# A residual on GpSimd, a chain behind the last maximum and fewer fills: one decoder layer on one Trainium2 core

## Chip, cores and metric

The kernel runs on one core of a Trainium2 chip. The metric is the device time of one execution in microseconds (us). The engines are TensorE (PE; its weight loads are PEld), VectorE (DVE), ScalarE (ACT), GpSimd (POOL) and SyncE (SP, which only issues transfers here). They run their own instruction lists and meet at semaphores.

## What is computed

Two batches of 256 tokens with 128 channels pass through three residual blocks, each followed by a layer norm. Block 1 reduces to this: a router scores every token, the upper half by rank is kept, and a kept token gets the token at the mirrored position added. Block 2 is cross attention with 16 heads of 8 channels over 512 context rows. Block 3 is a mixture of 8 experts (top 2 by sigmoid) and a shared one, 9 feed-forward passes per batch.

```python
x = _layernorm(x + _L0_attn_ref(x, ...))        # output.at[topk_index].set(x[l - 1 - topk_index])
x = _layernorm(x + _L0_xattn_ref(x, ctx, ...))  # softmax(q k^T * scale) v, then @ Wo + bo
x = _layernorm(x + _L0_ffn_ref(x, ...))         # shared + sum_e cw[..., e] * expert_e(x)
```

## The kernel before

Everything is in fp32. Products that need accuracy at speed are split into a high and a low fp32r part (`wg_hi`/`wg_lo`, `x2t_hi`/`x2t_lo`, `k_hi`/`k_lo`, `q_hi`/`q_lo`).

After a prologue (loads, router ranks of batch 0, layer norm of batch 0 by a formula that needs no rank, K and V projections) TensorE's list is one loop over steps n of 0 to 57, written out by hand. Steps 0 to 31 each hold `scores(n)` (L1004): queries by keys of four heads, two 128x512 tiles into one of two PSUM rings. VectorE takes their row maximum (L869, signal `maxima`); scores(n) waits for maximum n - 2. Every fourth step, at `max_step(g)` = 4g + 5, GpSimd splits the group's 16 maxima into two parts (`max_parts`, L326) and TensorE adds them to the queries (`max_rows`, L1063); ScalarE copies the result to `q_max`. From step 6 on, a unit u = n - 6 or n - 7 is computed a second time, transposed and with the maximum subtracted (`scores_t`, L1048), ScalarE takes its exponential (`exps`, L483), and eight steps behind step n, `p_v` (L1075) multiplies the probabilities by V, with a column of ones that gives the denominator.

`scores_t`, `max_rows` and all smaller pieces share three PSUM banks, `e_bank`. `e_ring` (L67) lists their order; `take_slot` (L1029) lets a piece wait until the piece three places ahead in this order has been read.

The smaller pieces are placed by two tables. `SIDE` (L57) says in which step a K or Q selection runs (`k0`, `k1`: one group's keys spread to a band layout; `q0`, `q1s`: the queries; `x1T`, `q1`: transposes and Q projection of batch 1). In `side` (L1180), each K selection has a matmul of ones ahead of it, `keep_busy(dst, 1)`, whose result nobody reads (here called a fill). In steps 6 to 8 two more fills follow the unit. `CHAIN_AT` (L64) says after which step's `p_v` batch 0's chain has its stations: output transposes (oT), transposes of the divided heads (hT), the output projection (attn), transposes of x2 (x2T), the expert router. Between two stations VectorE works: `divide` (L739), `copy_ht` (L764), `attn_out` with statistics (L753), `normalize` (L619), `split_x2t` (L768). In VectorE's list `divide(0)` stands behind maximum 28 and `copy_ht` behind maximum 30. GpSimd takes the power -0.5 of the variance (`power`, L297).

Steps 36 to 39 also hold the first gate and up products of the experts (`EARLY_UP`, L39). From step 40 on every step is one feed-forward pass: gate and up of pass f + 2 (L1157), down of pass f (L1174), while batch 1's chain is woven in.

Batch 1's first block runs beside steps 0 to 9: ranks on VectorE behind maximum 3 (`rank_rows`), `kept_rows(1)` and `residual_1(1)` behind maximum 4 (L663, L668), statistics behind maximum 5, the power on GpSimd behind `max_parts(0)`, the normalization on ScalarE in step 9 (`normalize_x1`, L457).

At the end the last pass gives the rows of two tiles, `finish_1` (L845) their statistics, GpSimd the power; then VectorE normalizes tile 2 (`out_of`, L858; stored by SP's queue) and GpSimd tile 3 (L370 to L373; stored by ACT's queue, L590).

Of the kernel before, what the change touches and what calls it, by code (L numbers as in the profile page):

```python
# [7 lines left out]
ALU = mybir.AluOpType  # L8
# [3 lines left out]
P = 128  # L12
# [5 lines left out]
KEEP = T // 2  # L18
# [17 lines left out]
E_BANKS = 3  # L36
FIRST_EXPERT = UNITS + PV_LAG

EARLY_UP = {36: ("gate", 0), 37: ("up", 0), 38: ("gate", 1), 39: ("up", 1)}  # L39
STEPS = FIRST_EXPERT + B * FFNS  # L40

LATE = 3
# [6 lines left out]
def unit_of(n):  # L49
# [5 lines left out]


SIDE = {0: (("k0", 1),), 1: (("k0", 2), ("q0", 1)), 2: (("k0", 3), ("q0", 2)), 3: (("k1", 0), ("q0", 3)),  # L57
        4: (("k1", 1), ("k1", 2)), 5: (("k1", 3),), 10: (("x1T", 1),), 11: (("q1", 0),), 13: (("q1s", 0),), 14: (("q1s", 1),)}

FILLED = (6, 7, 8)  # L60


CHAIN = ("oT", "hT", "attn", "x2T", "router")
CHAIN_AT = ((28, 30, 32, 35, 36), tuple(FIRST_EXPERT + f for f in (1, 2, 3, 5, 6)))  # L64


def e_ring():  # L67
# [22 lines left out]
def decoder_layer(nc, x_rows, x_flip, row_router, ctx_t, wq_bq, wk_bk, wv, wo_wr, bv_bo_br, w_gate, w_up, w_down, out):  # L90
    ctx = ExitStack()
    with ctx:
# [120 lines left out]
        q_full, q_hi_ready, q_lo_ready, q_sel_full, q_band_ready = (  # L213
            sem(n) for n in ("q_full", "q_hi_ready", "q_lo_ready", "q_sel_full", "q_band_ready"))
        x1T_full, x1t_ready = sem("x1T_full"), sem("x1t_ready")
        shift_ready = sem("shift_ready")
        scores_full, maxima = sem("scores_full"), sem("maxima")

        slot_full, slot_act = sem("slot_full"), sem("slot_act")
# [51 lines left out]
        def _(pool):  # L271
# [34 lines left out]
            pool.wait_ge(x1_ready, 1)  # L306
            nc.gpsimd.tensor_copy(ident_r[:, :], ident[:, :]).then_inc(ident_r_ready, 1)
            nc.gpsimd.memset(max_wide[:, :, :, :, :].bitcast(F32), 0.0).then_inc(wide_blank, 1)
            def residual_2():
                pool.wait_ge(ld["bias"], 16)  # L310
                for b in range(B):
                    pool.wait_ge(x1_ready, b + 1)
                    for t in range(TT * b, TT * b + TT):
                        last = nc.gpsimd.tensor_tensor(x1_bo[:, t, :], x1[:, t, :], bo_sb, ALU.add)
                    last.then_inc(x1_bo_ready, 1)
# [22 lines left out]
            for g in range(B * SETS):  # L338
                max_parts(g)
                if g == 0:  # L340
                    power(1, TT).then_inc(rstd_ready, 1)
                    pool.wait_ge(rstd_ready, 1)
                    nc.gpsimd.tensor_tensor(shift[:, :], neg_mean[:, :], rstd[:, TT:2 * TT], ALU.mult).then_inc(shift_ready, 1)
                    link(nc.gpsimd.memset(earlier8[:, :, :, :], 1.0))
                    nc.gpsimd.affine_select(out=earlier8[:, :, :, :], in_=earlier8[:, :, :, :], compare_op=ALU.is_gt, fill=0.0,
                                            base=0, pattern=[[0, TT], [1, EXPERTS], [-1, EXPERTS]],
                                            channel_multiplier=0).then_inc(earlier8_ready, 1)
                if g == 1:
                    residual_2()
                for i in range(done, min(2 * FFNS, done + (0, 3, 3, 3, 3, 3, 3, 0)[g])):  # L350
                    split_weights(i)
                    done = i + 1
            power(2, 0).then_inc(rstd_ready, 1)
            for f in range(B * FFNS):
# [11 lines left out]
                if m:  # L366
                    pool.wait_ge(added, m)
                x2_b = x2[:, TT * b:TT * b + TT, :].rearrange("p t d -> p (t d)")
                nc.gpsimd.tensor_tensor(x2_b, x2_b, scaled[:, m % 2, :], ALU.add).then_inc(added, 1)  # L369
            pool.wait_ge(rstd_ready, 5)  # L370
            last = B * TT - 1
            nc.gpsimd.tensor_scalar(out_sb[:, last, :], pre_ln[:, last, :], moments[:, last, 0:1], rstd[:, last:last + 1],
                                    ALU.subtract, ALU.mult).then_inc(last_ready, 1)  # L373

        @block.scalar
        def _(act):
# [174 lines left out]
            for n in range(FIRST_EXPERT):  # L551
                if n in (17, 25, 33):
                    copy_o((n - 17) // 8)
                if unit_of(n) is not None:
                    exps(unit_of(n))
                if n == 0:
                    spread_weights()
                for item in SIDE.get(n, ()):
                    if item[0] == "x1T":
                        copy_x1t(1)  # L560
                    elif item[0] == "q1":
                        q_hi_of(1)
                    else:
                        empty(item)
                if n == 9:
                    normalize_x1()
                if n == 37:
                    tanh_of(0)
                if n == 38:
                    exp_logits(0)  # L570
                for g in range(B * SETS):
                    if n == max_step(g):
                        q_max_of(g)
            copy_o(3)
            tanh_of(1)
            for f in range(B * FFNS):
# [16 lines left out]
        def _(dve):  # L593
# [66 lines left out]
                                                          op1=ALU.is_gt, accum_out=rank[:, lo + t:lo + t + 1])  # L660
                last.then_inc(rank_done, 1)

            def kept_rows(b):  # L663
                lo = TT * b
                dve.wait_ge(rank_done, b + 1)
                link(nc.vector.tensor_scalar(kept[:, lo:lo + TT], rank[:, lo:lo + TT], KEEP - 0.5, None, ALU.is_lt))

            def residual_1(b):  # L668
                dve.wait_ge(ld[f"flip{b}"], 16)
                for t in range(TT * b, TT * b + TT):  # L670
                    last = nc.vector.scalar_tensor_tensor(out=pre_ln[:, t, :], in0=flip_sb[:, t, :], scalar=kept[:, t:t + 1],
                                                          in1=x_sb[:, t, :], op0=ALU.mult, op1=ALU.add)
                link(last)
# [40 lines left out]
            rank_rows(0)  # L714
            dve.wait_ge(rstd_2_ready, 1)
            nc.vector.tensor_copy(moments_2[:, :, :, 1], var_eps_2[:, :, :])
            kept_rows(0)
            link(nc.vector.tensor_tensor(apart[:, :, :], moments_2[:, 1, :, :], moments_2[:, 0, :, :], ALU.subtract))
            for t in range(TT):
                nc.vector.scalar_tensor_tensor(out=picked[:, t, :], in0=apart[:, t, :], scalar=kept[:, t:t + 1],  # L720
                                               in1=moments_2[:, 0, t, :], op0=ALU.mult, op1=ALU.add)
            residual_1(0)
            for t in range(TT):
                last = nc.vector.tensor_scalar(x1[:, t, :], pre_ln[:, t, :], picked[:, t, 0:1], picked[:, t, 1:2],
                                               ALU.subtract, ALU.mult)
# [129 lines left out]
                link(nc.vector.bn_aggr(moments[:, z, :], stats[:, z, :]))  # L855
                nc.vector.tensor_scalar(var_eps[:, a:], moments[:, a:, 1], EPS, None, ALU.add).then_inc(var_ready, 1)

            def out_of(t, n, k):  # L858

                dve.wait_ge(rstd_ready, k + 1)  # L860
                for t in range(t, t + n):
                    last = nc.vector.tensor_scalar(out_sb[:, t, :], pre_ln[:, t, :], moments[:, t, 0:1], rstd[:, t:t + 1],
                                                   ALU.subtract, ALU.mult)
                last.then_inc(out_ready, 1)

            for n in range(STEPS_ATT):
                g, t, jp = n // 4, n // 2 % 2, n % 2
                dve.wait_ge(scores_full, n + 1)
                nc.vector.tensor_reduce(neg_max[:, g, t, 2 * jp:2 * jp + 2], ring[n % 2][:, :, :], AX.X,  # L869
                                        ALU.max, negate=True).then_inc(maxima, 1)  # L870
                if n == 0:
                    q_lo_of(0)
                if n == 3:
                    rank_rows(1)
                if n == 4:
                    kept_rows(1)
                    residual_1(1)
                if n == 5:
                    statistics_of(pre_ln, TT)
                    variance_of(TT, neg=True)  # L880
                if n == 11:
                    q_lo_of(1)
                if n == CHAIN_AT[0][0]:
                    divide(0)
                if n == CHAIN_AT[0][1]:
                    dve.wait_ge(ld["bv"], 16)
                    copy_ht()
            attn_out(0)
            normalize(x2, pre_ln, 0, 1, x2_ready)
            split_x2t()  # L890
# [6 lines left out]
            for f in range(B * FFNS):  # L897
# [17 lines left out]
                if f == FFNS - 1:  # L915
                    finish_0()
                if f == FFNS:
                    out_of(0, TT, 3)
            add_late()
            finish_1()  # L920
            out_of(TT, 1, 4)

        @block.tensor
        def _(pe):
# [104 lines left out]
            def take_slot(item):  # L1029
# [6 lines left out]
                elif i == 2:  # L1036
                    pe.wait_ge(q_lo_ready, 1)
                else:
                    kind = SLOTS[i - E_BANKS][0]
                    if kind in BY_ACT:  # L1040
                        pe.wait_ge(slot_act, taken_by_act(SLOTS[i - E_BANKS]))
                    else:
                        freed, times = {"q1": (q_lo_ready, 2), "oT": (h_ready, 1), "hT": (ht_ready, 1), "attn": (attn_ready, 1),
                                        "x2T": (x2t_hi_ready, 1), "router": (logits_ready, 1)}[kind]
                        pe.wait_ge(freed, times)
                return slot_bank(item)

# [129 lines left out]
                        last.then_inc(first_rows_full, 1)  # L1177
                last.then_inc(y_full, 1)

            def side(item):  # L1180
                kind, i = item
                dst = take_slot(item)
                if kind in ("k0", "k1"):
                    keep_busy(dst, 1)
                    last = k_select_into(dst[:, :], int(kind == "k1"), i)
                elif kind == "q0":
                    last = q_select_into(dst[:, 0:T], 0, i)
# [10 lines left out]
            for n in range(STEPS):  # L1198
# [2 lines left out]
                if unit_of(n) is not None:  # L1201
                    scores_t(unit_of(n))
                for item in SIDE.get(n, ()):
                    side(item)
                if n == 2:

                    pe.wait_ge(v_ready, 2)
# [7 lines left out]
                        pe.wait_ge(rank_done, 2)  # L1215
                    keep_busy(o_bank, 2)
                if n == FIRST_EXPERT - 1:
                    up(*EARLY_UP[n])
                v = n - PV_LAG
                if 0 <= v < UNITS and v % 2:  # L1220
                    p_v(v // 2, 0)
# [4 lines left out]
                        if n == at:  # L1226
                            kind(0)
                if n in EARLY_UP and n < FIRST_EXPERT - 1:
                    up(*EARLY_UP[n])
                if n >= FIRST_EXPERT:  # L1230
                    f = n - FIRST_EXPERT
                    if f + 2 < B * FFNS:
# [45 lines left out]
```

## Time and profile before

| | us |
|---|---|
| median of three timed runs | 124.64 (124.60 to 124.68) |
| profiled execution | 124.81 |
| its span, first to last instruction | 123.0 |
| PE busy | 113.9 |
| DVE busy | 93.9 |
| ACT busy | 73.4 |
| POOL busy | 46.2 |
| granted TensorE clock, mean | 0.996 of 2.4 GHz |

Busy times are those of the profiled execution. The 1.8 us between its time and its span lie before the first and after the last instruction. Matmuls are pipelined: the ends of their records are modelled and overlap the next one's start, so the start of a piece and its share of the chain of work say more than its duration.

### The profile page before, as it was taken

Reading aid. Unit: us, or ns where it says so; the run is one execution under the profiler, and the core shown is the slowest. Engines: PE = TensorE matmul, PEld = TensorE weight load, DVE = VectorE, ACT = ScalarE, POOL = GpSimd, SP = SyncE. Lnnn points to the kernel's source line nnn. Section 1 sums busy time; section 2 is a strip of 40 time slices with the busy share of each in tenths; the row PEclk is TensorE's granted clock in tenths of the full one; section 3 lists DMA queues with packets and bytes.
Section 4 is the critical chain, followed back from the end, with each engine's and each line's share of the span. In section 5 each row is a group of like instructions: output and inputs, shape, how many; then the busy total and the mean of one; then the engine's idle time right before and its main releaser. Section 6 shows DMA issues by size and latency. Waiting matters only on the chain.

```text
span 123.0 us, 2700 instructions
## 1 busy us (share of the span) xinstructions
PE 113.9 (93%) x988; PEld 87.0 (71%) x988; DVE 93.9 (76%) x203; ACT 73.4 (60%) x161; POOL 46.2 (38%) x97
## 2 busy tenths in 40 slices
PE   5996999989999999998999999999999999999920
PEld 5965766766465555545554657999999999999910
DVE  7598598999795988989863428876896699966671
ACT  0295585578977988987689473544365515535200
POOL 7723001045985669586512000222434304422213
PEclk9999999999999999999999999999999999999998
DMA  2899920000000000000000000000000000100001
GB/s 42 243 424 376 423 118 5 0 0 0 0 8 0 0 3 5 0 0 5 0 0 0 5 0 0 0 0 5 0 0 0 5 5 0 43 0 0 5 0 43
DMA packets 2877, 5.43 MB, mean 44 GB/s; under 512 B 432, under 2 KB 2224, under 8 KB 2480
## 3 DMA queue, kind: packets, MB, share of 16 engines
q1 hardware_dynamic: 1568, 4.26, 9.4%
q10 hardware_dynamic: 1296, 0.99, 2.6%
q8 instruction: 8, 0.13, 0.5%
q14 instruction: 5, 0.04, 0.1%
HBM read 4.99 MB, written 0.26 MB: 43 GB/s over the span
## 4 chain that ended last, share of the span: by engine, by line
PE 80%; DVE 8%; DMA 4%; issue 2%; ACT 2%; POOL 1%; POOLq 1%; DVEq 0%
PE ring L1157 22%; PE o_bank L1083 14%; PE e_bank L1174 12%; PE ring L1025 9%; PE e_bank L1059 7%; DMA x_sb<-x_rows_dram 4%; PE e_bank L928 2%; PE e_bank L1068 2%; PE o_bank L928 2%; PE e_bank L946 1%; PE e_bank L945 1%; PE e_bank L1071 1%; DVE x L822 1%; PE e_bank L1120 1%; PE e_bank L982 1%
## 5 line engine op out<-in xcount | busy, mean ns | idle before, releaser
L869 DVE TENSOR_REDUCE neg_max<-ring 128x2 f32<-128x1024 f32 x32 | 38.4, 1222 | 4.9 <-PE ring L1025 4.5
L490 ACT ACTIVATE probs<-e_bank 128x512 f32<-128x512 f32 x64 | 34.4, 595 | 9.3 <-PE e_bank L1059 8.7
L369 POOL TENSOR_TENSOR x<-x,scaled 128x256 f32<-128x256 f32 x14 | 10.4, 743 | 31.4 <-ACT scaled L534 17.9
L1083 PE MATMUL o_bank<-probs,v_aug 128*32 128x256 f32 x256 | 20.2, 391 | 0.0
L1059 PE MATMUL e_bank<-q_max,k_band 32*128 32x256 f32 x128 | 18.8, 325 | 0.3 <-ACT q_max L481 0.3
L1174 PE MATMUL e_bank<-wd_sb,ctx_sb 128*128 128x128 f32 x140 | 18.3, 274 | 0.0
L810 DVE SCALAR_TENSOR_TENSOR silu<-tanh_sb,ring 128x512 f32<-128x512 f32 x18 | 12.3, 685 | 7.2 <-ACT tanh_sb L518 6.9
L1174 PEld LDWEIGHTS e_bank<-wd_sb,ctx_sb 128*128 128x128 f32 x140 | 17.0, 191 | 0.0
L1025 PE MATMUL ring<-k_band,q_band 32*128 32x512 f32 x64 | 16.0, 494 | 0.0
L818 DVE TENSOR_TENSOR ctx_sb<-ring,silu 128x512 f32<-128x512 f32 x18 | 12.4, 692 | 3.7 <-PE e_bank L1174 3.3
L534 ACT ACTIVATE scaled<-e_bank,weight 128x128 f32<-128x128 f32 x24 | 7.5, 364 | 11.8 <-PE e_bank L1174 11.8
L1059 PEld LDWEIGHTS e_bank<-q_max,k_band 32*128 32x128 f32 x128 | 12.6, 183 | 2.6 <-issue 1.0
L518 ACT ACTIVATE tanh_sb<-ring 128x512 f32<-128x512 f32 x18 | 10.8, 601 | 4.7 <-PE ring L1157 4.2
L1025 PEld LDWEIGHTS ring<-k_band,q_band 32*128 32x128 f32 x64 | 5.9, 181 | 10.3 <-issue 8.9
L1157 PE MATMUL ring<-x2t_hi,wg_hi 128*128 128x256 f32 x36 | 11.7, 325 | 0.0
L928 PE MATMUL e_bank<-all_one 128*128 128x128 f32 x46 | 9.4, 358 | 1.3 <-DVE all_one L627 1.3
L1157 PE MATMUL ring<-x2t_hi,wu_hi 128*128 128x256 f32 x36 | 10.3, 285 | 0.0
L1157 PE MATMUL ring<-x2t_hi,wu_lo 128*128 128x256 f32 x36 | 10.2, 282 | 0.0
L1157 PE MATMUL ring<-x2t_lo,wg_hi 128*128 128x256 f32 x36 | 10.2, 282 | 0.0
L1157 PE MATMUL ring<-x2t_lo,wu_hi 128*128 128x256 f32 x36 | 10.1, 281 | 0.0
L1157 PE MATMUL ring<-x2t_hi,wg_lo 128*128 128x256 f32 x36 | 10.1, 281 | 0.0
L928 PEld LDWEIGHTS e_bank<-all_one 128*128 128x128 f32 x46 | 8.0, 257 | 2.8 <-DVE all_one L627 1.3
(173 smaller groups left out, 197.2 us busy)
## 6 DMA issues: line engine op xcount, KB each, us to landing
wg_sb<-w_gate_dram SPq DMA_DIRECT2D x1, 1152.0 KB, 9.4
wu_sb<-w_up_dram SPq DMA_DIRECT2D x1, 1152.0 KB, 11.7
wd_sb<-w_down_dram SPq DMA_DIRECT2D x1, 1152.0 KB, 14.0
ctx_sb<-ctx_t_dram ACTq DMA_DIRECT2D x2, 256.0 KB, 5.7
flip_sb<-x_flip_dram SPq DMA_DIRECT2D x2, 128.0 KB, 5.2
x_sb<-x_rows_dram ACTq DMA_DIRECT2D x1, 128.0 KB, 4.3
x_sb<-x_rows_dram SPq DMA_DIRECT2D x1, 128.0 KB, 5.6
out_dram<-x SPq DMA_DIRECT2D x1, 128.0 KB, 1.9
```

What stands on the lines that cost most here:

```text
L369: nc.gpsimd.tensor_tensor(x2_b, x2_b, scaled[:, m % 2, :], ALU.add).then_inc(added, 1)
L490: nc.scalar.activation(probs[:, w % 3, 2 * jp + half, :, :], src[:, :].rearrange("p (c t) -> p c t", c=2), ACT.Exp, scale=SCALE).then_inc( ...
L518: nc.scalar.activation(tanh_sb[:, f % 2, :], g_bank[f % 2], ACT.Tanh, scale=0.5).then_inc(tanh_done, 1)
L810: nc.vector.scalar_tensor_tensor(out=silu2[:, f % 2, :], in0=tanh_sb[:, f % 2, :], scalar=1.0, in1=g_bank[f % 2], op0=ALU.add, op1=ALU.mul ...
L818: nc.vector.tensor_tensor(hidden[:, f % 2, :, :].rearrange("p c t -> p (c t)"), u_bank[f % 2], silu2[:, f % 2, :], ALU.mult).then_inc(hidd ...
L869: nc.vector.tensor_reduce(neg_max[:, g, t, 2 * jp:2 * jp + 2], ring[n % 2][:, :, :], AX.X, ALU.max, negate=True).then_inc(maxima, 1)
L928: nc.tensor.matmul(dst[:, 0:P], all_one[:, 0:P], all_one[:, 0:P], start=True, stop=True)
L1025: last = nc.tensor.matmul(dst[:, jj, :], q_band[band, b, s, P * t:P * t + P], k_band[band, b, s, :], start=True, stop=True, tile_position= ...
L1059: last = nc.tensor.matmul(dst[:, T * cc:T * cc + T], k_band[band, b, s, P * c:P * c + P], q_max[band, g % 2, :], start=True, stop=True, ti ...
L1083: last = nc.tensor.matmul(o_bank[32 * j:32 * j + 32, 0:T], v_aug[:, b, 2 * cp + cc, 4 * I_OF[s] + j, :], probs[:, w % 3, j, cc, :], start= ...
L1157: last = nc.tensor.matmul(dst[f % 2][:, T * c:T * c + T], w[:, e, P * c:P * c + P], x[:, b, :], start=(k == 0), stop=(k == 2))
L1174: last = nc.tensor.matmul(rows_of(f, t), hidden[:, f % 2, c, P * t:P * t + P], wd_sb[:, e, c, :], start=(c == 0), stop=(c == IC - 1))
```

## The change

- Batch 1's residual of the first block (`kept`, a multiply and an add over both tiles) is formed by GpSimd, behind `max_parts(0)`; VectorE waits for `residual_ready` ahead of the statistics behind maximum 5.
- The chain of batch 0 moves from steps 28, 30, 32, 35, 36 to 31, 32, 33, 35, 37. On VectorE `divide(0)` and `copy_ht` stand behind all 32 maxima. ScalarE's exponential of batch 0's logits stands behind the last unit. The bank of x2T is free once `x2t_ready` is signalled, no longer at `x2t_hi_ready`.
- The Q selections of batch 1 move from steps 13 and 14 to 14 and 18.
- `side` gets the step and runs the fill ahead of a K selection only for n > 3.
- VectorE normalizes both last tiles, one signal each.
- `EARLY_UP` holds tuples of pieces, with the same pieces in the same steps.

```diff
-EARLY_UP = {36: ("gate", 0), 37: ("up", 0), 38: ("gate", 1), 39: ("up", 1)}
+EARLY_UP = {36: (("gate", 0),), 37: (("up", 0),), 38: (("gate", 1),), 39: (("up", 1),)}
...
-        4: (("k1", 1), ("k1", 2)), 5: (("k1", 3),), 10: (("x1T", 1),), 11: (("q1", 0),), 13: (("q1s", 0),), 14: (("q1s", 1),)}
+        4: (("k1", 1), ("k1", 2)), 5: (("k1", 3),), 10: (("x1T", 1),), 11: (("q1", 0),), 14: (("q1s", 0),),
+        18: (("q1s", 1),)}
...
-CHAIN_AT = ((28, 30, 32, 35, 36), tuple(FIRST_EXPERT + f for f in (1, 2, 3, 5, 6)))
+CHAIN_AT = ((31, 32, 33, 35, 37), tuple(FIRST_EXPERT + f for f in (1, 2, 3, 5, 6)))
...
+            def residual_1():
+
+                pool.wait_ge(rank_done, 2)
+                link(nc.gpsimd.tensor_scalar(kept[:, TT:2 * TT], rank[:, TT:2 * TT], KEEP - 0.5, None, ALU.is_lt))
+                pool.wait_ge(ld["flip1"], 16)
+                link(nc.gpsimd.tensor_tensor(pre_ln[:, TT:, :], flip_sb[:, TT:, :],
+                                             kept[:, TT:2 * TT].unsqueeze(2).to_broadcast([P, TT, D]), ALU.mult))
+                pool.wait_ge(ld["x1"], 16)
+                nc.gpsimd.tensor_tensor(pre_ln[:, TT:, :], pre_ln[:, TT:, :], x_sb[:, TT:, :], ALU.add).then_inc(residual_ready, 1)
...
                 if g == 0:
+                    residual_1()
                     power(1, TT).then_inc(rstd_ready, 1)
...
-            pool.wait_ge(rstd_ready, 5)
-            last = B * TT - 1
-            nc.gpsimd.tensor_scalar(out_sb[:, last, :], pre_ln[:, last, :], moments[:, last, 0:1], rstd[:, last:last + 1],
-                                    ALU.subtract, ALU.mult).then_inc(last_ready, 1)
...
-                if n == 38:
-                    exp_logits(0)
...
+            exp_logits(0)
             copy_o(3)
             tanh_of(1)
...
-                if n == 4:
-                    kept_rows(1)
-                    residual_1(1)
                 if n == 5:
+                    dve.wait_ge(residual_ready, 1)
                     statistics_of(pre_ln, TT)
                     variance_of(TT, neg=True)
                 if n == 11:
                     q_lo_of(1)
-                if n == CHAIN_AT[0][0]:
-                    divide(0)
-                if n == CHAIN_AT[0][1]:
-                    dve.wait_ge(ld["bv"], 16)
-                    copy_ht()
+            divide(0)
+            dve.wait_ge(ld["bv"], 16)
+            copy_ht()
             attn_out(0)
...
-            out_of(TT, 1, 4)
+            out_of((TT,), 4, out_ready)
+            out_of((TT + 1,), 4, last_ready)
...
-                                        "x2T": (x2t_hi_ready, 1), "router": (logits_ready, 1)}[kind]
+                                        "x2T": (x2t_ready, 1), "router": (logits_ready, 1)}[kind]
...
                 if kind in ("k0", "k1"):
-                    keep_busy(dst, 1)
+                    if n > 3:
+                        keep_busy(dst, 1)
```

## Rows read from the trace of the kernel before

**Rows 1.** Page: busy time of each engine, and VectorE's costliest group
```profile
PE 113.9 (93%) x988; PEld 87.0 (71%) x988; DVE 93.9 (76%) x203; ACT 73.4 (60%) x161; POOL 46.2 (38%) x97
...
L869 DVE TENSOR_REDUCE neg_max<-ring 128x2 f32<-128x1024 f32 x32 | 38.4, 1222 | 4.9 <-PE ring L1025 4.5
```

**Rows 2.** Busy time by stretch: us, PE, PEld, DVE, ACT, POOL, granted clock, DMA
```profile
14.60:24.90 10.30, 10.30 (x54) 6.83 (x53) 9.00 (x16) 7.06 (x16) 0.41 (x2) 1.00 0.17 68
...
41.40:55.37 13.97, 13.97 (x168) 7.51 (x164) 12.98 (x12) 12.72 (x27) 10.48 (x23) 1.00 0.01 2
55.37:76.25 20.88, 20.09 (x206) 12.03 (x202) 13.11 (x31) 13.93 (x29) 4.74 (x11) 1.00 0.01 2
76.25:116.40 40.15, 40.15 (x349) 39.92 (x345) 30.98 (x70) 19.57 (x48) 11.79 (x16) 1.00 0.02 5
```

**Rows 3.** Chain of work that ended last, front: start us, us, what
```profile
14.70 0.42 PE ring L1025
15.12 0.42 PE e_bank L928 x2
15.55 0.23 PE e_bank L945
```

**Rows 4.** VectorE's timeline of the front: start us, us, line, idle before
```profile
15.17 1.23 DVE L869 TENSOR_REDUCE neg_max<-ring 128x2 f32<-128x1024 f32 x1 [0.57 <-PE ring L1025]
16.32 0.48 DVE L684 SCALAR_TENSOR_TENSOR q_lo<-e_bank,wqb_sb,q_hi 128x256 fp32r<-128x256 f32 x1
...
19.81 1.23 DVE L869 TENSOR_REDUCE neg_max<-ring 128x2 f32<-128x1024 f32 x1 [0.55 <-PE ring L1025]
20.95 0.47 DVE L658 SCALAR_TENSOR_TENSOR junk<-o_bank,rw,later 128x256 f32<-128x256 f32 x1
...
23.09 0.61 DVE L671 SCALAR_TENSOR_TENSOR pre_ln<-flip_sb,kept,x_sb 128x128 f32<-128x128 f32 x2
```

**Rows 5.** ScalarE's timeline of the front
```profile
18.92 0.69 ACT L418 ACTIVATE k_band<-e_bank,one_rows 128x512 fp32r<-128x512 f32 x1 [0.61 <-PE e_bank L946]
...
25.78 1.09 ACT L490 ACTIVATE probs<-e_bank 128x512 f32<-128x512 f32 x2 [0.59 <-PE e_bank L1059]
```

**Rows 6.** GpSimd's timeline, 20 to 33 us
```profile
21.10 0.20 POOL L334 CAST max_wide<-neg_max 128x8 fp32r<-128x8 f32 x1 [8.79 <-DVE neg_max L869]
...
28.68 0.87 POOL L314 TENSOR_TENSOR x_bo<-x,bias_sb 128x128 f32<-128x128 f32 x2
...
31.60 0.73 POOL L324 TENSOR_TENSOR wg_lo<-wg_sb,wg_hi 128x256 fp32r<-128x256 f32 x1
```

**Rows 7.** Busy time of PE in steps 13 and 14: us, busy, clock, DMA, GB/s
```profile
34.77:37.43 2.66, 2.50 (x25) 1.00 0.03 9
37.43:39.12 1.69, 1.69 (x24) 1.00 0.00 0
```

**Rows 8.** Chain of work that ended last, steps 28 to 32
```profile
56.68 0.60 PE e_bank L1103 x4
...
63.09 0.66 PE e_bank L1120 x4
```

**Rows 9.** TensorE's timeline, steps 29 and 36
```profile
58.24 0.39 PE L1068 MATMUL e_bank<-q_band,ident_r 128*128 128x256 f32 x1 [0.53 <-DVE h_rows L749]
...
69.38 0.58 PE L1139 MATMUL e_bank<-wor_sb,x2t 128*128 128x8 f32 x4 [0.20 <-DVE x2t L775]
```

**Rows 10.** VectorE's timeline, normalization of x2
```profile
66.02 0.60 DVE L622 TENSOR_SCALAR x<-pre_ln,moments,rstd 128x128 f32<-128x128 f32 x2 [0.82 <-POOL rstd L299]
```

**Rows 11.** Timeline of the tail, all engines
```profile
120.08 0.35 DVE L862 TENSOR_SCALAR x<-pre_ln,moments,rstd 128x128 f32<-128x128 f32 x1 [0.82 <-POOL rstd L299]
120.15 0.87 POOL L372 TENSOR_SCALAR x<-pre_ln,moments,rstd 128x128 f32<-128x128 f32 x1
...
121.06 0.35 ACTq L590 DMA_DIRECT2D out_dram<-x  x1
```

**Rows 12.** TensorE's timeline ahead of the front
```profile
11.54 0.44 PE L973 MATMUL e_bank<-ident,x 128*128 128x128 f32 x2 [0.85 <-DVE x L724]
```

More of the change, by code:

```diff
@@ L215, in decoder_layer @@
         x1T_full, x1t_ready = sem("x1T_full"), sem("x1t_ready")
-        shift_ready = sem("shift_ready")
+        residual_ready, shift_ready = sem("residual_ready"), sem("shift_ready")
         scores_full, maxima = sem("scores_full"), sem("maxima")
@@ L661, in rank_rows, with kept_rows, residual_1 @@
                 last.then_inc(rank_done, 1)
[L663 to L670, printed above, removed]
+            def kept_rows():
+                dve.wait_ge(rank_done, 1)
+                link(nc.vector.tensor_scalar(kept[:, 0:TT], rank[:, 0:TT], KEEP - 0.5, None, ALU.is_lt))
+            def residual_1():
+                for t in range(TT):
                     last = nc.vector.scalar_tensor_tensor(out=pre_ln[:, t, :], in0=flip_sb[:, t, :], scalar=kept[:, t:t + 1],
@@ L716, in _ @@
             nc.vector.tensor_copy(moments_2[:, :, :, 1], var_eps_2[:, :, :])
-            kept_rows(0)
+            kept_rows()
             link(nc.vector.tensor_tensor(apart[:, :, :], moments_2[:, 1, :, :], moments_2[:, 0, :, :], ALU.subtract))
@@ L721, in _ @@
                                                in1=moments_2[:, 0, t, :], op0=ALU.mult, op1=ALU.add)
-            residual_1(0)
+            residual_1()
             for t in range(TT):
@@ L856, in finish_1, with out_of @@
                 nc.vector.tensor_scalar(var_eps[:, a:], moments[:, a:, 1], EPS, None, ALU.add).then_inc(var_ready, 1)
-            def out_of(t, n, k):
+            def out_of(tiles, k, signal):
                 dve.wait_ge(rstd_ready, k + 1)
-                for t in range(t, t + n):
+                for t in tiles:
                     last = nc.vector.tensor_scalar(out_sb[:, t, :], pre_ln[:, t, :], moments[:, t, 0:1], rstd[:, t:t + 1],
                                                    ALU.subtract, ALU.mult)
-                last.then_inc(out_ready, 1)
+                last.then_inc(signal, 1)
             for n in range(STEPS_ATT):
@@ L917, in _ @@
                 if f == FFNS:
-                    out_of(0, TT, 3)
+                    out_of(range(TT), 3, out_ready)
             add_late()
             finish_1()
-            out_of(TT, 1, 4)
+            out_of((TT,), 4, out_ready)
+            out_of((TT + 1,), 4, last_ready)
         @block.tensor
@@ L1178, in down, with side @@
                 last.then_inc(y_full, 1)
-            def side(item):
+            def side(n, item):
                 kind, i = item
@@ L1203, in _ @@
                 for item in SIDE.get(n, ()):
-                    side(item)
+                    side(n, item)
                 if n == 2:
@@ L1217, in _ @@
                 if n == FIRST_EXPERT - 1:
-                    up(*EARLY_UP[n])
+                    for part in EARLY_UP[n]:
+                        up(*part)
                 v = n - PV_LAG
@@ L1228, in _ @@
                 if n in EARLY_UP and n < FIRST_EXPERT - 1:
-                    up(*EARLY_UP[n])
+                    for part in EARLY_UP[n]:
+                        up(*part)
                 if n >= FIRST_EXPERT:
```

## The prediction

> **What bounds the kernel now.** The page first: TensorE (PE) is busy for 93% of the span; the next engine, VectorE (DVE), spends most of its time in 32 maxima of 1.22 us [rows 1]. Busy time is an average, so I cut the span at TensorE's steps n [rows 2]: steps 0 to 5 (14.6 to 24.9) and steps 17 to 27 (41.4 to 55.4), where TensorE has no gap; steps 28 to 39 (55.4 to 76.25), where 0.8 us are idle; and from 76.25 to 116.4 the experts, 40.15 of 40.15 us busy. TensorE works its list in order, so what the change takes out of this list, or out of its waits, comes off the end, unless another engine is nearly as late. The experts are not touched. The forecast is therefore a sum over four places: the front, steps 13 to 18, the chain of batch 0, and the tail. The profiled execution took 124.81 us (span 123.0 and 1.8 around it); the three timed runs have a median of 124.64. I sum against 124.81 and take the 0.17 off.
>
> **Part 1, the front: four fills fewer.** On TensorE a front step is one scores piece (0.42), one fill (0.42) and one K selection (two of 0.23) [rows 3], from step 1 on a Q selection (0.24) too. `side` now leaves the fill out for n of 0 to 3, so four go (at 15.12 and three like it): 4 x 0.42 = 1.68 us. What is late next? In step 0 the K selection ends at 15.5 and scores(1) follows at once. In step 1 the K selection ends at about 16.4, and the first Q selection needs VectorE's `q_lo`, which runs from 16.32 for 0.48 behind the first maximum [rows 4]. TensorE waits until 16.8: 0.40 given back. Step 2 then starts at 17.05 and ends, with the row transposes, at 18.4; step 3 ends at 19.53, where scores(4) began at 20.81. Gain 1.28.
> Is VectorE then the bound? Maximum 1 starts at 16.7, and one comes every 1.15 us (15.17 to 16.32 [rows 4]): maxima 1 to 3 end at 20.15. The two rank instructions (from 20.95 now, 0.40 apart [rows 4]) take 0.8, so maximum 4 runs from 20.95 to 22.1. scores(4) waits for maximum 2 (19.0), scores(5), at 21.55, for maximum 3 (20.15): no wait. ScalarE's K copies (0.69, with 0.61 idle before one [rows 5]) fit too. From step 4 to the first exponentials everything keeps its distances. Part 1 is -1.28. Bounds: -1.68 with no wait, -0.8 with half a microsecond of further waits; I take the worked value, since its one wait comes from rows.
>
> **Part 2, GpSimd forms batch 1's residual.** VectorE loses `kept` and two fused instructions (0.61 together [rows 4]), some 0.85 us with their links. They lay beside TensorE's work, so this alone pays nothing: had they stayed, the maximum of step 6 would still end 0.15 before scores(8), due at 26.35, asks for it. GpSimd gets `kept` (nearest row the small cast, 0.20) and a multiply and an add of 128x256, which the trace doesn't show there: nearest row 0.73 each, upper bound two 128x128 adds, 0.87 [rows 6]. It waits for the ranks (20.95 in the new count) and is done at 21.05 + 0.20 + 0.08 + 0.73 + 0.08 + 0.73 = 22.9, or 23.15 by the upper bound. The new wait stands on VectorE after maximum 5, at 23.25, so it costs nothing by 0.1 to 0.35; if it were late by x, queued behind it are the statistics and the maximum of step 6, with 1.0 us between that and scores(8). Queued behind the residual on GpSimd are the power for `rstd`, which waits for those statistics anyway, and the split weights, needed in step 36. Cost 0, bounds 0 to +0.2.
> GpSimd's row is 0.73 for 128x256, VectorE's 0.61 for the same elements fused [rows 4, 6]. The Trainium skill, GPSIMD Engine Reference, section 3.1, measured a GpSimd add at 1.96 times VectorE's time, which speaks against this move: by estimate two passes would take 2.4 us and `residual_ready` would come near 23.7, 0.4 after VectorE asks. The 1.0 us behind maximum 6 would swallow that too.
>
> **Part 3, batch 1's Q selection moves from steps 13 and 14 to 14 and 18.** Step 13 takes 2.66 us, step 14 1.69, TensorE's busy time in them 2.50 and 1.69 [rows 7]. Steps 17 to 27 take 13.97 for 11 [rows 2]: 1.27 each, 1.53 with max rows and 1.25, 1.05, 1.24 without. Without its selection step 13 is such a 1.53, and its unit still waits 0.24 for ScalarE: 1.78, so -0.88. Step 14 keeps one selection. Step 18 gets one: 1.69 - 1.05 = +0.64, of which 0.09 falls into a 0.19 wait for ScalarE that this step has already: +0.55. More isn't covered, since ScalarE is itself busy for 12.7 of 13.97 us there [rows 2] and gets a copy of about 0.6. Sum -0.33; bounds -0.7 (all hidden in waits) and +0.2 (ScalarE late throughout steps 17 to 20).
>
> **Part 4, batch 0's chain behind the last maximum.** Now: output transposes, 0.60, in step 28 [rows 8]; in step 29 the max rows wait 0.53 for the bank that `divide` frees; the router waits 0.20, 0.26 with its load, for x2's last copy [rows 9]. After: steps 28, 29, 30 cost 1.24, 1.53, 1.25, so step 31 begins at 59.39 on the old scale and ends with the transposes at 61.04. VectorE has maximum 31 behind it at about 61.05, so `divide` starts at once and takes the 0.96 of before (57.28 to 58.24 [rows 8, 9]), to 62.0. Step 32 (1.06 and the h transposes, 0.37) ends at 62.47; the copy of `ht`, 0.48, holds the max rows of step 33 for 0.1; step 33 with attn (0.66) ends at 64.66, where step 32 ended at 63.75 [rows 8]. From there to x2 take 2.87 (63.75 to the end of two normalizations at 66.62 [rows 8, 10]), so x2 is there at 67.55. Over it lie now only steps 34 and 35 (2.2), no longer step 33: a new wait of 0.7 ahead of the x2 transposes, which end at 68.0, as before (67.99). The stall removed in step 29 is given back there. What is left is the router, a step later with x2's copy long done: -0.26. The logits' exponent moves behind the last unit on ScalarE; routing then ends 21.2 us after step 28 begins, before the tanh that VectorE needs next (21.5): hidden. Taking x2T's bank at `x2t_ready` costs nothing (69.24 against 69.95). Bounds: -0.7, if the serial part shrinks, and +0.5, if ScalarE or VectorE enter step 31 half a microsecond late.
>
> **Part 5, the tail.** GpSimd's last tile takes 0.87 from 120.15, and its store is issued at 121.06; VectorE's tile starts at 120.08 [rows 11], and two on VectorE take 0.60 [rows 10]. So the second is ready at 120.68 and its store goes at 120.72: -0.34, with the landing as before; bounds -0.25 and -0.38. `EARLY_UP` as tuples keeps the order: 0.
>
> Sum: -1.28 + 0 - 0.33 - 0.26 - 0.34 = -2.21. 124.81 - 2.21 = 122.60, less 0.17: **122.4 us**.
>
> **Rivals.**
> (a) The fills stood in a shadow: VectorE or ScalarE sets the front's pace, and only the 0.4 of step 0 comes off. For it: VectorE would have no gap from 15.2 to 23.3. Against: today it idles 0.55 ahead of maximum 3 [rows 4], and ScalarE 0.61 ahead of a copy [rows 5]. Gain 0.4 + 0.33 + 0.26 + 0.34 = 1.3: 123.3.
> (b) The chain is dearer: everything from maximum 31 to x2 is serial, 6.5 us over five short steps, so each delay in it shows in full; the x2 transposes wait 1.5 instead of 0.7. Against: each link is from a row. 0.8 more: 123.2.
> (c) Slower than before, by the clock. The fills keep TensorE busy; today the granted clock is 1.00 of 2.4 GHz in every stretch to 116.4 [rows 2], in spite of an idle 0.85 us at 11.5 [rows 12]. If it fell to 1.2 GHz over steps 1 to 3, their 2.9 us of work would take 5.8: 122.4 + 2.9 = 125.3; the sign turns once more than 2.2 us of TensorE's work run at the low level. Against: the idle that I find there is 0.4 us, less than what the clock bore. The Trainium skill, TensorE: Matmul & The Clock Gate, Part 1, states that the clock is halved after the engine idles and comes back once it has been kept busy; by that rule taking fills out is a risk exactly here, and the 0.85 us above, which left the clock alone, speaks for a small one.
> (d) Parts 3 and 4 come near their lower bounds, 0.7 less in all: 121.7.
>
> **How the numbers follow.** Forecast 0.62, (a) 0.13, (b) 0.12, (d) 0.06, (c) 0.05, and 0.02 for losses that cancel the gain. "Same" is within 0.2%, 0.25 us, about what a measurement of this kernel can tell from no change. Forecast, (a), (b) and (d) are all faster: faster 0.93, same 0.02, slower 0.05. The range takes in (a) and (b) with their own spread and reaches almost to (d): 121.8 to 123.6.
>
> **What would show it.** Scores of step 4 near 19.5, one wait of 0.4 for `q_lo`, the first exponentials (25.78 before [rows 5]) near 24.5, VectorE without a gap from 15.2 to 24; step 13 0.9 shorter, step 18 0.55 longer; no wait for `h_rows` in step 29, one of about 0.7 ahead of the x2 transposes, none ahead of the router; the last store issued about 0.3 after the one before it. Wrong would be a granted clock under 1.00 before 60 us, VectorE waiting for GpSimd after maximum 5, or more than 1.2 us of waiting for x2.

## The result and the profile after

The changed kernel takes 124.02 us (median, 123.87 to 124.30) beside 124.62 for the kernel before on the same chip: ratio 0.9955, 95% interval 0.9942 to 0.9968. It is faster by 0.6 us, where 2.2 were forecast; 124.02 lies outside the range of 121.8 to 123.6. The profiled execution took 124.00 against 124.81, 0.81 less. The ratios and their intervals leave out executions in a slower state, the medians and ranges do not. Step 0 starts up to 0.5 us apart in the profiled executions of this document (14.34 to 14.82), so below I count from the start of step 0 and between steps.

The page of the changed kernel, the lines that answer to [rows 1]:

```profile
PE 113.0 (92%) x980; PEld 85.8 (70%) x980; DVE 93.5 (77%) x201; ACT 73.5 (60%) x161; POOL 46.9 (38%) x99
...
L875 DVE TENSOR_REDUCE neg_max<-ring 128x2 f32<-128x1024 f32 x32 | 38.4, 1222 | 5.0 <-PE ring L1028 4.8
```

Busy time by stretch, columns as in [rows 2], cut at the same steps: steps 17 to 27, 28 to 39, and the experts.

```profile
40.23:54.86 14.63, 14.63 (x172) 8.12 (x169) 12.96 (x12) 13.18 (x28) 10.49 (x23) 1.00 0.00 1
54.86:75.81 20.95, 20.06 (x207) 12.05 (x203) 13.18 (x31) 13.90 (x29) 4.75 (x11) 1.00 0.01 2
75.81:115.97 40.16, 40.16 (x349) 39.95 (x345) 30.97 (x70) 19.61 (x48) 11.78 (x16) 1.00 0.02 5
```

The experts are unchanged, 40.16 for 40.15, and the granted clock stayed 1.00. Steps 17 to 27 took 0.66 more (14.63 for 13.97), steps 28 to 39 0.07 more (20.95 for 20.88), where I had forecast 0.26 less.

The front, in the chain of work that ended last (start us, us, what), answers to [rows 3]:

```profile
15.14 0.43 PE e_bank L948
15.58 0.23 PE e_bank L949
15.81 0.43 PE ring L1028 x2
...
16.90 0.05 issue
16.95 0.36 PE e_bank L953
...
20.73 0.42 PE e_bank L931 x2
21.15 0.24 PE e_bank L948
```

L948 is the first half of a K selection, L931 a fill. Behind a fill that half has a share of 0.24 (21.15); with the fill gone, behind the scores, it has 0.43 (15.14). So 0.2 of the share goes to whatever stands first behind the scores, and the fill had it before. TensorE's timeline has the starts. Step 0 before, with the fill (L928):

```profile
14.63 0.50 PE L1025 MATMUL ring<-k_band,q_band 32*128 32x512 f32 x2
15.06 0.49 PE L928 MATMUL e_bank<-all_one 128*128 128x128 f32 x2
15.30 0.48 PE L945 MATMUL e_bank<-k_hi,sel_k_hi 128*128 128x512 f32 x1
...
15.94 0.50 PE L1025 MATMUL ring<-k_band,q_band 32*128 32x512 f32 x2
```

Step 0 after, without it:

```profile
14.65 0.50 PE L1028 MATMUL ring<-k_band,q_band 32*128 32x512 f32 x2
15.08 0.50 PE L948 MATMUL e_bank<-k_hi,sel_k_hi 128*128 128x512 f32 x1
...
15.74 0.50 PE L1028 MATMUL ring<-k_band,q_band 32*128 32x512 f32 x2
```

The selection starts 0.24 behind the fill, and the step takes 1.09 for 1.31: the fill was worth 0.22.

VectorE's timeline of the front, then GpSimd's, with the residual (L314 to L319):

```profile
21.39 1.22 DVE L875 TENSOR_REDUCE neg_max<-ring 128x2 f32<-128x1024 f32 x1
22.78 1.23 DVE L875 TENSOR_REDUCE neg_max<-ring 128x2 f32<-128x1024 f32 x1 [0.17 <-PE ring L1028]
23.92 0.48 DVE L615 BATCH_NORM_STATS2 stats<-pre_ln 128x6 f32<-128x128 f32 x2
```

```profile
21.57 0.23 POOL L314 TENSOR_SCALAR kept<-rank 128x2 f32<-128x2 f32 x1 [0.34 <-DVE junk L666]
21.88 0.61 POOL L316 TENSOR_TENSOR pre_ln<-flip_sb,kept 128x256 f32<-128x256 f32 x1
22.57 0.74 POOL L319 TENSOR_TENSOR pre_ln<-pre_ln,x_sb 128x256 f32<-128x256 f32 x1
```

VectorE reads the residual at 23.92 without a wait; it was ready at 23.31. VectorE itself idles 0.17 ahead of maximum 5 here, so it does not set TensorE's pace. Steps 13, 14 and 18 on TensorE (us, busy, clock, DMA share, GB/s), the first two answering to [rows 7]:

```profile
34.19:35.96 1.77, 1.77 (x22) 1.00 0.02 5
35.96:37.94 1.98, 1.98 (x22) 1.00 0.05 8
41.76:43.68 1.92, 1.92 (x22) 1.00 0.00 0
```

Step 18 before:

```profile
42.93:44.18 1.25, 1.25 (x18) 1.00 0.00 0
```

Step 13 fell from 2.66 to 1.77, step 14 grew from 1.69 to 1.98, step 18 from 1.25 to 1.92.

TensorE's timeline of batch 0's chain, where [rows 9] had the waits for `h_rows` and for x2's last copy:

```profile
62.03 0.66 PE L1062 MATMUL e_bank<-q_max,k_band 32*128 32x256 f32 x4
62.78 0.38 PE L1071 MATMUL e_bank<-q_band,ident_r 128*128 128x256 f32 x1
...
67.59 0.41 PE L1132 MATMUL e_bank<-ident,x 128*128 128x128 f32 x2 [0.81 <-DVE x L630]
```

Both old waits are gone; one of 0.81 stands ahead of the x2 transposes. The tail, answering to [rows 11]:

```profile
119.67 0.60 DVE L868 TENSOR_SCALAR x<-pre_ln,moments,rstd 128x128 f32<-128x128 f32 x2 [0.82 <-POOL rstd L300]
120.04 0.35 SPq L268 DMA_DIRECT2D out_dram<-x  x1
120.31 0.35 ACTq L598 DMA_DIRECT2D out_dram<-x  x1
```

The last store goes out 0.64 after VectorE starts; it was 0.98 (120.08 to 121.06). That is the forecast 0.34.

### The profile page after: what moved, and what is told of

Same layout as the page of the kernel before. It is cut to its first block, busy times and chain, and to the rows that moved or that the text cites. A ratio compares the mean times of both kernels' runs of the same rounds, so it can differ in the third digit from the quotient of the medians.

```text
span 122.3 us, 2687 instructions
## 1 busy us (share of the span) xinstructions
PE 113.0 (92%) x980; PEld 85.8 (70%) x980; DVE 93.5 (77%) x201; ACT 73.5 (60%) x161; POOL 46.9 (38%) x99
## 4 chain that ended last, share of the span: by engine, by line
PE 79%; DVE 6%; issue 5%; DMA 4%; POOL 2%; ACT 1%; POOLq 1%; DVEq 0%
PE ring L1160 21%; PE o_bank L1086 14%; PE e_bank L1177 11%; PE ring L1028 9%; PE e_bank L1062 7%; DMA x_sb<-x_rows_dram 4%; PE e_bank L1071 2%; PE e_bank L948 2%; PE o_bank L931 2%; PE e_bank L949 1%; PE e_bank L953 1%; PE e_bank L1074 1%; PE e_bank L1123 1%; PE e_bank L985 1%; PE e_bank L931 1%
## 5 line engine op out<-in xcount | busy, mean ns | idle before, releaser
L300 POOL TENSOR_TENSOR rstd<-var_eps,neg_half 128x2 f32<-128x2 f32 x5 | 3.6, 711 | 16.7 <-DVE var_eps L624 12.1
L1086 PEld LDWEIGHTS o_bank<-probs,v_aug 128*32 128x32 f32 x256 | 5.1, 108 | 4.3 <-ACT probs L499 1.0
```

The costliest lines, as they stand in the source:

```text
L1086: last = nc.tensor.matmul(o_bank[32 * j:32 * j + 32, 0:T], v_aug[:, b, 2 * cp + cc, 4 * I_OF[s] + j, :], probs[:, w % 3, j, cc, :], start= ...
```

## Experiments: the parts one by one

Theory on record: a fill costs TensorE 0.42. New theory, from the trace of the changed kernel: 0.22 to 0.24, and parts 3 and 4 are worth nothing. Four kernels carry one part each, built on the kernel before, and ran on one chip (kernel before there: 124.72).

**Four fills gone, nothing else.**

```diff
                 if kind in ("k0", "k1"):
-                    keep_busy(dst, 1)
+                    if n > 3:
+                        keep_busy(dst, 1)
```

> Only the four fills of steps 0 to 3 are gone. The theory on record says 0.42 us each, 1.68, less 0.40 of waiting for q_lo: scores of step 4 move from 20.81 to about 19.5 and the time falls by 1.28. The theory formed from the trace of the changed kernel says that a fill costs TensorE's list only 0.22 to 0.24, since its record overlaps the next piece's start: four save 0.9, q_lo takes 0.3 back, and the time falls by 0.6 (scores of step 4 near 20.2). Neither expects the clock to fall.

Measured: 124.11, ratio 0.9949 (0.9932 to 0.9965), 0.6 less. TensorE's timeline, scores of steps 0 and 4:

```profile
14.34 0.50 PE L1025 MATMUL ring<-k_band,q_band 32*128 32x512 f32 x2
...
19.92 0.50 PE L1025 MATMUL ring<-k_band,q_band 32*128 32x512 f32 x2
```

5.58 us from step 0 to step 4, as in the changed kernel, where the kernel before has 6.18 (14.63 to 20.81). The whole gain of the change outside the tail is this 0.60. The 1.28 on record falls.

**The tail alone.**

```diff
-            nc.gpsimd.tensor_scalar(out_sb[:, last, :], pre_ln[:, last, :], moments[:, last, 0:1], rstd[:, last:last + 1],
-                                    ALU.subtract, ALU.mult).then_inc(last_ready, 1)
...
-            out_of(TT, 1, 4)
+            out_of((TT,), 4, out_ready)
+            out_of((TT + 1,), 4, last_ready)
```

> Only the last tile's normalization goes from GpSimd to VectorE. Both theories: the last store is issued 0.34 earlier (0.35 us after the first tile's end falls to 0.25), the time falls by 0.3 to 0.35. A rival, that the first tile's store ends last, expects no change.

Measured: 124.36, ratio 0.9973 (0.9952 to 0.9994), 0.34 by the ratio, with a wide interval. The two stores are issued at 120.33 and 120.59, the last one 0.63 after VectorE starts (119.96), for 0.98 before. The forecast holds.

**The Q selections alone.**

```diff
-        ... 13: (("q1s", 0),), 14: (("q1s", 1),)}
+        ... 14: (("q1s", 0),), 18: (("q1s", 1),)}
```

> Only batch 1's Q selections move from steps 13 and 14 to 14 and 18. The theory on record: -0.88 in step 13, +0.55 in step 18, step 14 unchanged, the time falls by 0.33. The new theory: step 14 grows by 0.3 because ScalarE's exponentials come back to back and the selection waits for the bank, step 18 by 0.65, and the time stays within 0.1.

Measured: 124.73, ratio 1.0003 (0.9982 to 1.0023); the 0.33 on record would be 0.9974. TensorE's steps 13, 14 and 18:

```profile
34.53:36.30 1.77, 1.77 (x22) 1.00 0.05 14
36.30:38.29 1.99, 1.99 (x22) 1.00 0.00 0
42.11:44.03 1.92, 1.92 (x22) 1.00 0.00 0
```

The pattern of the changed kernel: -0.89, +0.30, +0.67. The wait for ScalarE that left step 13 came back in step 14, and none of the selection in step 18 was covered. From step 0 to step 28 it takes 40.79, before 40.74.

**Batch 0's chain alone.** With the logits' exponential and the signal for x2T's bank, as in the change.

```diff
-CHAIN_AT = ((28, 30, 32, 35, 36), ...)
+CHAIN_AT = ((31, 32, 33, 35, 37), ...)
...
-                if n == CHAIN_AT[0][0]:
-                    divide(0)
-                if n == CHAIN_AT[0][1]:
-                    dve.wait_ge(ld["bv"], 16)
-                    copy_ht()
+            divide(0)
+            dve.wait_ge(ld["bv"], 16)
+            copy_ht()
```

> Only batch 0's chain moves (31, 32, 33, 35, 37, with the logits' exponential behind the last unit and x2T's bank taken at x2t_ready). The theory on record: the wait for h_rows in step 29 goes, one of 0.7 ahead of the x2 transposes comes, the router saves 0.26: -0.26. The new theory, from the changed kernel's trace: the step with max rows of group 7 is 0.25 longer than worked out and attn to x2 takes 0.1 longer, so 0.9 are waited for x2 and the time changes by 0 to +0.1.

Measured: 124.75, ratio 1.0008 (0.9989 to 1.0027): no gain. In this chain TensorE's list shows one wait:

```profile
68.11 0.41 PE L1126 MATMUL e_bank<-ident,x 128*128 128x128 f32 x2 [0.80 <-DVE x L621]
```

From step 28 to the last p_v pair 19.96 us pass (55.37 to 75.33), before 19.88.

## Experiments: what a fill costs, and what the residual's move is worth

These four stand on the changed kernel and ran beside the kernel before (124.71).

**The residual back on VectorE.**

```diff
-                    residual_1()
                     power(1, TT).then_inc(rstd_ready, 1)
...
+                if n == 4:
+                    kept_rows(1)
+                    residual_1(1)
                 if n == 5:
-                    dve.wait_ge(residual_ready, 1)
                     statistics_of(pre_ln, TT)
```

> The changed kernel with batch 1's residual back on VectorE, behind maximum 4. Theory (TensorE's list sets the pace, VectorE has cover): the maximum of step 5 comes 0.85 later, the time is that of the changed kernel within 0.1. Rival (in the faster front VectorE is nearly the bound, so the move to GpSimd is what lets the fills' removal pay): scores of steps 6 to 8 come up to 0.5 later and the time rises by as much.

Measured: 123.85, ratio 0.9929 (0.9913 to 0.9945). Scores of steps 0 and 6 start at 14.71 and 23.90, 9.19 apart, in the changed kernel also 9.19 (14.65, 23.84), and all later steps keep their distances. The move is worth nothing here; the rival falls. As TensorE's list has the same times and the profiled executions took 124.05 and 124.00, this run also stands for the changed kernel on this chip, where that kernel itself was not timed. Why the ratio here is 0.0026 lower than the changed kernel's on the other chip stays open; nothing in the list shows it.

**Two fills where one is left.**

```diff
                     if n > 3:
-                        keep_busy(dst, 1)
+                        keep_busy(dst, 2)
```

> The changed kernel with two fills instead of one ahead of the three K selections that still have one (steps 4 and 5). If a fill costs 0.42, as its share of the chain of work says: +1.26. If it costs 0.21 to 0.24, as the starts of the pieces behind it say: +0.65 to +0.7. If they lie in a shadow of VectorE: less than 0.3.

Measured: 124.66, ratio 0.9995 (0.9979 to 1.0010), 0.81 above the run before; steps 4 and 5 take 4.27 (20.25 to 24.52) for 3.61 (20.23 to 23.84), so 0.66, 0.22 for each fill. The rest of the 0.81 is within the two intervals. TensorE's timeline:

```profile
20.68 0.71 PE L931 MATMUL e_bank<-all_one 128*128 128x128 f32 x4
21.15 0.47 PE L948 MATMUL e_bank<-k_hi,sel_k_hi 128*128 128x512 f32 x1
```

Two fills and 0.47 us until the next piece starts, 0.24 each, though their records end at 0.71. The 0.42 is not what a fill costs; 1.26 would have come of it.

**The first Q selection a step later.**

```diff
-... 1: (("k0", 2), ("q0", 1)), 2: (("k0", 3), ("q0", 2)), 3: (("k1", 0), ("q0", 3)),
+... 1: (("k0", 2),), 2: (("k0", 3), ("q0", 1)), 3: (("k1", 0), ("q0", 2), ("q0", 3)),
```

> The changed kernel with batch 0's Q selections one step later (step 2: one, step 3: two), so that the first no longer waits for q_lo. Theory: the 0.3 of waiting in step 1 goes, the rest of the list is the same: -0.3, unless scores(4) or ScalarE's copies become late. Rival (VectorE's maxima set the front's pace once the fills are out): no gain.

Measured: 123.65, ratio 0.9916 (0.9900 to 0.9932), 0.20 under the run with the residual on VectorE; step 0 to step 4 takes 5.28 (14.36 to 19.64) for 5.58. The wait for `q_lo` was worth 0.30 in the list; the times alone (123.48 to 123.87, against 123.62 to 124.05) would not tell it from no gain.

**The x2 transposes in step 36.**

```diff
-EARLY_UP = {36: (("gate", 0),), 37: (("up", 0),), 38: (("gate", 1),), 39: (("up", 1),)}
+EARLY_UP = {37: (("gate", 0),), 38: (("up", 0), ("gate", 1)), 39: (("up", 1),)}
...
-CHAIN_AT = ((31, 32, 33, 35, 37), ...)
+CHAIN_AT = ((31, 32, 33, 36, 37), ...)
```

> The changed kernel with the x2 transposes in step 36 instead of 35 and the early expert products in steps 37 (gate 0), 38 (up 0, gate 1) and 39 (up 1). Theory: the 0.8 to 0.9 of waiting for x2 is covered by step 36's unit and p_v (1.0), the router then waits 0.2 to 0.3 for x2's last copy: the first of the last p_v pair starts 0.5 to 0.6 earlier, counted from step 28, and the time falls by as much. Rival: the later gate product pushes tanh, the last unit and the routing on, and nothing or a loss remains.

Measured: 123.34, ratio 0.9891 (0.9873 to 0.9910), 0.51 under the run with the residual on VectorE. TensorE's timeline:

```profile
67.12 0.64 PE L1086 MATMUL o_bank<-probs,v_aug 128*32 128x256 f32 x8
67.69 0.44 PE L1132 MATMUL e_bank<-ident,x 128*128 128x128 f32 x2
```

No wait stands ahead of the x2 transposes. From step 28 to the last p_v pair 19.37 pass (54.81 to 74.18), in the changed kernel 19.95: 0.58. The diff also moves the early expert products, but the stall that went is that of x2: it had eaten what the move of the chain set free.

## Experiments: towards a faster kernel, and past it

These four build on each other and ran on one chip (kernel before: 124.69).

**Both edits together.** The two diffs above, nothing else.

> The changed kernel with both edits of the two runs before: batch 0's Q selections one step later, and the x2 transposes in step 36 with the early expert products in 37, 38 and 39. They sit in different stretches of TensorE's list, so they should add: 0.3 + 0.6 less than the changed kernel, about 123.1, ratio to the kernel before 0.987.

Measured: 122.98, ratio 0.9859 (0.9835 to 0.9882). Against the run with the residual on VectorE the ratio is 0.0070 lower, 0.87 us, and the two lists had lost 0.30 and 0.58. They add.

**No fill ahead of any K selection.**

```diff
                 if kind in ("k0", "k1"):
-                    if n > 3:
-                        keep_busy(dst, 1)
```

> As the run before, and without the last three fills ahead of K selections (steps 4 and 5). Theory (0.22 each on TensorE's list): scores of step 6 come 0.66 earlier and the time falls by 0.6 more. VectorE, which idled 0.33 ahead of maximum 5 and 0.2 ahead of maximum 7, has just enough cover. Rivals: VectorE is the bound by then and no more than 0.3 comes off; or the granted clock falls below 1.00 and the time rises.

Measured: 122.39 (122.13 to 122.49), ratio 0.9807 (0.9783 to 0.9832), 0.59 under the run before; step 0 to step 6 takes 8.21 for 8.89, so 0.23 a fill. The clock stayed at 1.00 up to 60 us. This version beats the kernel before by 2.3 us and the changed kernel by about 1.8, by its ratio against 0.9955, or by 1.5 against the 0.9929 of the run that stands for it.

**No fill in steps 6 to 8 either.**

```diff
-                    keep_busy(o_bank, 2)
+                    pass
```

> As the run before, and without the fills of steps 6 to 8: no fill is left after the prologue's. TensorE's list loses 3 x 0.43 = 1.3. Theory: here VectorE's maxima (1.15 each) and the wait for the maxima of group 1 take over, TensorE waits between steps 7 and 9, and only 0.5 to 0.8 comes off. Rival, the clock: TensorE now idles about 1.5 us in sum between 22 and 28 us, and if the granted clock falls there the time rises instead.

Measured: 124.16 (122.47 to 125.32), ratio 0.9933 (0.9904 to 0.9962), by the ratios 1.6 above the run before. All twelve executions have a mean granted clock of 0.949 to 0.980, the five of the run before 0.986 to 0.997. Busy time on TensorE by stretch: us, busy, granted clock, DMA share, GB/s.

```profile
22.00:25.00 3.00, 2.37 (x17) 1.00 0.03 5
25.00:28.00 3.00, 2.75 (x13) 0.77 0.00 0
28.00:31.00 3.00, 3.00 (x23) 0.50 0.00 0
31.00:34.00 3.00, 3.00 (x24) 0.59 0.00 0
34.00:37.00 3.00, 3.00 (x38) 1.00 0.01 3
```

The same view of the run with fills in steps 6 to 8:

```profile
22.00:25.00 3.00, 2.68 (x19) 1.00 0.00 0
25.00:28.00 3.00, 3.00 (x23) 1.00 0.00 0
28.00:31.00 3.00, 3.00 (x33) 1.00 0.00 0
```

TensorE's timeline has the waits ahead of the fall:

```profile
23.87 0.39 PE L1062 MATMUL e_bank<-q_max,k_band 32*128 32x256 f32 x2 [0.32 <-ACT q_max L490]
...
25.06 0.49 PE L1062 MATMUL e_bank<-q_max,k_band 32*128 32x256 f32 x2 [0.37 <-ACT probs L499]
...
26.71 0.79 PE L1028 MATMUL ring<-k_band,q_band 32*128 32x512 f32 x2 [0.17 <-DVE neg_max L875]
```

Until step 9 the list is 0.82 ahead (11.89 from step 0, against 12.71), about as the theory said. Then the granted clock goes to 0.50, 1.2 GHz, a p_v of eight matmuls takes 1.08 instead of 0.64, and step 12 begins 1.7 later (19.27 from step 0, against 17.55). The fall comes at 26.6, in the third of these short waits (0.32, 0.37 and 0.17 us); the first, 0.32 for ScalarE, also stands in the run with the fills. The Trainium skill, TensorE: Matmul & The Clock Gate, Part 1, says that this clock is halved after idling; the trace agrees in the halving, 1.00 to 0.50 behind these waits, and in the return, 1.00 again by 34 us. The rival (c) of the prediction is real, only not at the fills that the change took out.

**The same with the residual on VectorE.** The diff is that of the residual's experiment, on this kernel.

> As the run before, with batch 1's residual back on VectorE. If VectorE is the bound of the front once no fill is left, its 0.85 us there now show: 0.6 to 0.85 slower than the run before. If TensorE or ScalarE still bound it: no difference, as there was none with the fills.

Measured: 125.90 (124.05 to 128.75), ratio 1.0019 (0.9982 to 1.0057), by the ratios 1.1 more. The times mix VectorE and the clock, which stayed low longer here (0.50 from 26 to 43 us in the profiled execution). The clock was 1.00 until 25.9, inside the wait ahead of the scores of step 8, in TensorE's timeline:

```profile
26.11 0.79 PE L1030 MATMUL ring<-k_band,q_band 32*128 32x512 f32 x2 [0.87 <-DVE neg_max L875]
```

They start 11.61 from step 0 (14.50), in the run before 10.76 (25.58, from 14.82): 0.85, all of VectorE's residual, and the wait names a maximum. So where no fill covers it, the move to GpSimd is worth 0.85 up to step 8; what of that would reach the end at a full clock is not shown. In the changed kernel it is worth nothing.

## Why the prediction was wrong

The profiled executions differ by 0.81, my sum was 2.21. By its steps:

- **Part 1, -1.28; measured -0.60, outside its bounds of -1.68 and -0.8. This is the step that failed most: "four fills" at "4 x 0.42 = 1.68 us".** It is 0.68 of the 1.41 by which the sum was off. The 0.42 was a share of the chain of work, which is cut at the modelled ends of the records. I had taken such a share for as good as a start; the starts were right, the share was not. Start to start, a fill takes 0.24, and taking one out shortens the list by 0.22; the other 0.2 of its share passes to the K selection that now stands behind the scores (0.43 for 0.24). Four are worth 0.9; of that 0.3 went to the wait for `q_lo`, which I had seen and put at 0.40. What I called the bound without any wait, -1.68, wasn't reachable; the row that would have shown it lay in the trace of before, a K selection starting 0.24 behind its fill (15.30 behind 15.06).
- **Part 2, 0; measured 0.** The residual was ready 0.6 before VectorE read it (23.31, 23.92), more than my 0.1 to 0.35: with the smaller gain in front both came later than worked out, VectorE by more. GpSimd's passes took 0.61 and 0.74, 1.35 for VectorE's 0.61 fused: 1.0 and 1.2 times a VectorE pass, not the 1.96 of the Trainium skill's page (GPSIMD Engine Reference, section 3.1) at its larger size; the measurement decides.
- **Part 3, -0.33; measured +0.07, 0.40 of the 1.41.** Step 13 came as worked out (1.77 for 1.78). "Step 14 keeps one selection" failed as a reason for no change: the wait for ScalarE that had stood in step 13 moved there, +0.29. Step 18 cost 0.67, not 0.55; nothing of it was covered.
- **Part 4, -0.26; measured +0.07, 0.33 of the 1.41.** Steps 28 to 30 took 4.02 and `divide` came at once, as worked out. Attn ended 9.61 after step 28 began, not 9.29: step 33 took 2.44, not 2.19, its unit and its max rows waiting 0.1 to 0.2 more each. From attn to x2 it was 2.97, not 2.87, and the transposes began 0.15 after it. The x2 transposes so began 12.73 after step 28, where 12.2 was worked out. Behind them more came back than the router's 0.26: 8.22 from there to step 40, for 8.70. The mechanism (stall moved, not removed) was right; the serial path was 0.55 longer than worked out and 0.22 more came back behind it, which leaves +0.07 of the -0.26.
- **Part 5, -0.34; measured -0.34.**

The sum of the measured parts is -0.60 + 0 + 0.07 + 0.07 - 0.34 = -0.80, the 0.81 of the profiled executions. The timed runs say 0.6 for the changed kernel, and 0.9 for the run that equals it in TensorE's list, on another chip; the sum lies between. Of the rivals, (a) was nearest for the front (0.4, measured 0.60), but for another reason: TensorE, not VectorE, set the front's pace, the fill was just cheaper. (b) happened in part: the chain was 0.55 longer, of its 0.8, but the wait for x2 was 0.81, not 1.5. (c) did not happen in the change and does happen once the fills of steps 6 to 8 are gone too. Its price was also summed too low: steps 1 to 3 hold 3.6 us of work by the pieces of part 1 (15.5 to 19.53, less the wait of 0.40), not 2.9.

## What to carry to other kernels

Price a matmul from start to start, or as the difference of two steps with and without it, never by its record or its share of the chain: here the share said 0.42 and the list lost 0.22. Here a wait moved away from one piece came back at the next that asked the same engine for a bank, so follow the releasing engine for two more steps before you book a gain, and put a serial chain's next station one step later than its bare sum, with independent work ahead of it: one such step was worth 0.58. The fills of this kernel cost time where TensorE was the bound, and where it had short waits the clock fell without them; take them out stretch by stretch and read the granted clock after each.

## What the runs showed of the hardware that was not expected

- The same matmul of 128x512 behind a piece of ones has a chain share of 0.24, behind the 32-row scores 0.43.
- The clock bore the removal of all seven fills in steps 0 to 5, and 0.85 us of idling at 11.5 [rows 12], yet it fell to 0.50 when the six fills of steps 6 to 8 (by estimate 0.43 us a step, from the 0.22 of one) were missing too and TensorE waited three times for 0.17 to 0.37. It was back at 1.00 by 34 us in that profiled execution and only at 43 in the one with the residual on VectorE, and the times spread: 122.47 to 125.32 without those fills, where the kernel with those fills had 122.13 to 122.49.
